# Gate rows and their selector widened from 40 to 128 partitions

### Which function is being tuned?

```python
router_logits = x @ w_gate.T
topk_vals, topk_idx = jax.lax.top_k(router_logits, TOP_K)
router_weights = jax.nn.softmax(topk_vals.astype(jnp.float32), axis=-1).astype(x.dtype)
gates = jnp.zeros((T, E), x.dtype).at[jnp.arange(T)[:, None], topk_idx].add(router_weights)
hmid = jax.nn.gelu(jnp.einsum('th,eih->tei', x, w_fc), approximate=False)
y = jnp.einsum('tei,ehi->teh', hmid, w_proj)
out = jnp.einsum('teh,te->th', y, gates)
```

### Which lines change?

`g_t` and `one_r` get 128 partitions in place of 40 (GR). `one_r` is filled from the first 8 columns of the identity over all partitions, and its rows 32 to 39 are then overwritten with ones on their diagonal, as before. GpSimd writes zeros to `g_t` once. VectorE still writes only the 40 rows. The gate product takes all 128 rows of both.

```diff
-        one_r = sb("one_r", NE, F32R, GR)
+        one_r = sb("one_r", NE, F32R)
...
-        g_t = sb("g_t", N2, F32R, GR)
+        g_t = sb("g_t", N2, F32R)
...
                         last = nc.tensor.matmul(F[:, e * w:(e + 1) * w],
-                                                one_r[:, 2 * m + e:2 * m + e + 1].to_broadcast([GR, P]),
+                                                one_r[:, 2 * m + e:2 * m + e + 1].to_broadcast([P, P]),
                                                 g_t[:, ss[0] * T:ss[0] * T + w], start=True, stop=True)
...
-                nc.vector.tensor_copy(one_r[0:LO_ROW, :], ident[0:LO_ROW, 0:NE]).then_inc(const_dve, 1)
+                nc.vector.tensor_copy(one_r[:, :], ident[:, 0:NE]).then_inc(const_dve, 1)
+                dve.wait_ge(const_dve, 6)
                 nc.vector.tensor_copy(one_r[LO_ROW:GR, :], ident[LO_ROW:GR, LO_ROW:GR]).then_inc(const_dve, 1)
                 dve.wait_ge(const_dve, 7)
...
-                    nc.vector.tensor_copy(g_t[:, c], F[0:GR, c]).then_inc(gate_copied, 1)
+                    if g == 0:
+                        dve.wait_ge(const_pool, 4)
+                    nc.vector.tensor_copy(g_t[0:GR, c], F[0:GR, c]).then_inc(gate_copied, 1)
...
                     nc.gpsimd.memset(vx[:, :], 0.0).then_inc(const_pool, 1)
+                    pool.wait_ge(ld_const, 16)
+                    nc.gpsimd.tensor_scalar(g_t[:, :], const[:, 0:N2], 0.0, 1.0, ALU.mult, ALU.mult).then_inc(const_pool, 1)
```

### Where does the old version spend its time?

The page is one execution under the profiler, slowest core; times in us unless marked ns, Lnnn a source line. Parts: engine busy times, 40 slices in busy tenths (PEclk is TensorE's granted clock), DMA queues, the critical chain, the costliest instruction groups (busy, mean ns, idle before and its releaser), DMA issues.

```text
span 370.9 us, 8508 instructions; the slowest of 8 cores (360.5 to 370.9 us)
## 1 busy us (share of the span) xinstructions
PE 331.2 (89%) x2864; PEld 297.6 (80%) x2864; DVE 238.8 (64%) x981; ACT 214.1 (58%) x703; POOL 119.9 (32%) x129
## 2 busy tenths in 40 slices
PE   0278699999899999999899999998998998999994
PEld 0277589897897879889788999997887887888894
DVE  1566577675756597576677754857466768876734
ACT  2345366683667277566736985566459645964400
POOL 2233122431234233442412533532333553262112
PEclk9869969999999999999999999999998999999679
DMA  7967764656320124242011042150000000000000
GB/s 180 279 205 168 222 201 141 180 179 153 108 69 1 58 79 134 83 135 58 3 59 57 31 139 63 40 161 0 2 2 1 2 3 1 30 2 1 30 0 28
DMA packets 20055, 30.45 MB, mean 82 GB/s; under 512 B 2230, under 2 KB 9910, under 8 KB 20014
## 3 DMA queue, kind: packets, MB, share of 16 engines
q1 hardware_dynamic: 20014, 29.93, 27.6%
HBM read 19.96 MB, written 9.96 MB: 81 GB/s over the span
## 4 chain that ended last, share of the span: by engine, by line
PE 63%; issue 9%; DVE 7%; DMA 7%; ACT 5%; POOL 5%; SPq 3%; DVEq 0%; POOLq 0%
PE ps_f L544 10%; PE ps_f L545 9%; PE ps_f L546 9%; PE ps_t L747 7%; PE ps_s L732 7%; PE ps_mo L589 4%; DMA vx<-in_wk 4%; PE ps_mo L575 3%; POOL prob L1282 3%; PE ps_av L770 3%; ACT prob L871 3%; PE ps_av L776 3%; PE ps_f L630 2%; DMA bias<-bias_scratch 2%; PE ps_s L575 2%
## 5 line engine op out<-in xcount | busy, mean ns | idle before, releaser
L871 ACT ACTIVATE prob<-prob,low 128x128 f32<-128x128 f32 x256 | 99.7, 391 | 66.5 <-DVE low L1182 66.1
L1282 POOL TENSOR_TENSOR prob<-prob,inv 128x512 f32<-128x512 f32 x64 | 67.9, 1061 | 166.3 <-DVE inv L1191 166.2
L1202 DVE COPY prob_t<-ps_t 128x512 f32<-128x512 f32 x64 | 43.9, 686 | 27.1 <-PE ps_t L747 26.8
L871 ACT ACTIVATION_READ_ACCUMULATOR prob<-prob,low 128x1 f32 x256 | 47.9, 187 | 0.0
L747 PE MATMUL ps_t<-const,prob 128*128 128x128 f32 x256 | 41.5, 285 | 5.1 <-POOL prob L1282 4.5
L1182 DVE CUSTOM_DVE_ANT_0 prob<-ps_s,bias 128x128 f32<-128x128 f32 x128 | 29.5, 286 | 15.5 <-PE ps_s L732 9.9
L747 PEld LDWEIGHTS ps_t<-const,prob 128*128 128x128 f32 x256 | 28.5, 142 | 13.1 <-POOL prob L1282 9.1
L1182 DVE CUSTOM_DVE_ANT_0 prob<-ps_s,const 128x128 f32<-128x128 f32 x128 | 29.3, 285 | 5.0 <-PE ps_s L732 4.9
L589 PE MATMUL ps_mo<-wp_s,at 128*128 128x256 f32 x128 | 29.4, 382 | 0.0
L1001 DVE TENSOR_TENSOR c_s<-ps_f,const 128x512 f32<-128x512 f32 x32 | 21.4, 683 | 8.4 <-PE ps_f L630 6.5
L630 PE MATMUL ps_f<-toep,r_st 120*128 120x256 f32 x64 | 14.8, 329 | 13.1 <-DVE r_st L989 9.2
(11 more groups left out here) (182 smaller groups left out, 931.7 us busy)
## 6 DMA issues: line engine op xcount, KB each, us to landing
bias_scratch<-c_s SPq DMA_DIRECT2D x32, 256.0 KB, 2.7
bias<-bias_scratch SPq DMA_DIRECT2D x32, 256.0 KB, 3.3
raw<-in_x_t SPq DMA_DIRECT2D x4, 256.0 KB, 3.9
at<-in_wv SPq DMA_DIRECT2D x2, 512.0 KB, 10.3
raw<-in_ctx_t SPq DMA_DIRECT2D x4, 256.0 KB, 3.2
wp_s<-in_wproj SPq DMA_DIRECT2D x1, 1024.0 KB, 11.1
x<-in_wfc_t SPq DMA_DIRECT2D x4, 256.0 KB, 3.6
xn<-in_x SPq DMA_DIRECT2D x4, 256.0 KB, 3.4
```

The lines of the kernel that those rows point to most:

```text
L871: nc.scalar.activation(p[:, h * T:(h + 1) * T], p[:, h * T:(h + 1) * T], ACT.Exp, bias=low[k % 2][:, h:h + 1], scale=-1.0, accum_out=total ...
L1202: nc.vector.tensor_copy(prob_t[k % 2][:, :], TP[:, :]).then_inc(prob_out[kind], 1)
L1282: nc.gpsimd.tensor_tensor(p, p, inv[k % 2][:, :].unsqueeze(2).to_broadcast([P, 4, T]), ALU.mult).then_inc(normed[kind], 1)
```

### What were the times without the change?

| | before |
|---|---|
| time, median of 3 | 372.44 us (372.2 to 376.37) |
| profiled execution, its time | 372.69 us |
| its span on the slowest core (core 2) | 370.9 us |
| spans of the 8 cores | 360.5 to 370.9 us |
| TensorE busy | 331.2 us, 89% |
| VectorE busy | 238.8 us, 64% |
| ScalarE busy | 214.1 us, 58% |
| GpSimd busy | 119.9 us, 32% |
| granted TensorE clock, mean of core 2 | 0.958 |
| chain that ended last | PE 63%, issue 9%, DVE 7%, DMA 7%, ACT 5%, POOL 5% |

### Did it help?

The kernel now needs 0.82% less time.

The time went from a median of 373.08 us to 369.56 us, 22 runs each. The ratio, over the runs in which no die was held at a lower clock, is 0.9918 with a 95% interval of 0.989 to 0.9946: about 3.1 us (2.0 to 4.1) fewer, faster beyond the measurement's noise and well inside 2%.

A forecast was written before the change was run, and what follows sets the result against it. TensorE, busy 89% of the span, was taken to set the pace around the gate products. Twenty pairs at 0.27 us made 5.4 us, of which 63% left 3.4 us, giving 369.0 us, range 365.3 to 372.9 us.

The forecast's parts named there:

- The extra time of a gate pair comes from two changes of mode, in and out: At the 40-row gate products on TensorE: the engine empties its pipe on the way in and out; 128 rows remove both.
- 0.27 us lost per pair: A gate pair between other TensorE products takes 0.63 us for three steps, against 0.36 us at 0.12 us each.
- Twenty pairs times 0.27 us, 5.4 us of TensorE time: The 40 gate products come as 20 pairs; their whole loss was put at 5.4 us of TensorE time.
- Some pairs stand beside split products or beside waits: Gate pairs beside products split anyway or beside waits: off the chain a gain fills idle time; no separate size given.
- 63% of it counts, TensorE's share of the chain: TensorE does 63% of the chain that ended last, so 3.4 us of the 5.4 us remain.
- In the last stage the pairs lie on the chain, 0.36 us each: Gate pairs of the last stage lie on the chain that ended last themselves, at 0.36 us each.
- GpSimd's write of zeros, estimated at 0.5 us and off the path: One added 128x256 write on GpSimd, busy 32% of the span: 0.5 us, at most 0.2 us on the path.
- The other side, that the broadcast stationary is what costs: At the gate products: the stationary, which stays, costs the extra time; nothing gained, first slot delayed, 373 us; no separate chance.

### Why was the prediction right?

The forecast was 369.0 us, 3.4 us fewer, within 2%; the change took off 3.1 us (2.0 to 4.1) and ended at 369.56 us. **The main cause: with 40 rows the gate products lay on the narrow side of a step between 64 and 72 rows, and on the way into and out of such products TensorE's next weight load was not ahead of its product. With zero rows up to 128 the pair between two full products takes 0.46 us in place of 0.85 us over four steps.** (Below, the two sides of the step are called modes, and a full product is one of 120 or 128 rows with a stationary as wide.) With the wide tiles and the write of zeros kept and 64 rows in the product, the ratio to the kernel before was 1.0022 (0.9986 to 1.0058); with 72 rows it was 0.9922 (0.9888 to 0.9957), the whole gain. The Trainium skill, "TensorEngine Tiling (Array Packing)", section "Key Properties", says "Mode switching requires drain", and its section "Available Configurations" has a row tiling of 64 rows and one of 32; the step between 64 and 72 rows agrees. The trace shows the load coming late, and doesn't show whether the array was drained.

- *The extra time of a gate pair comes from two changes of mode, in and out.* This held: with one product of each pair at 128 rows and the other at 40, the pair between full products still took 0.87 us; a cost per narrow product would have halved the loss. That the engine empties its pipe at each change stays a reading.
- *0.27 us lost per pair.* Too small for a pair between full products. The forecast's reading stopped at the first product behind the pair; the one after that came 0.22 us later in place of 0.11 us. The clean pair of 256 columns lost 0.39 us, one of 128 columns 0.28 us.
- *Twenty pairs times 0.27 us, 5.4 us of TensorE time.* This is the term that was mis-sized: about 3.0 us came of it. Between the same two products, by the medians over the cores that kept the full clock, the stretch with the four pairs of the first group (198.86 to 224.62 us before the change) fell from 25.76 to 24.85 us, by 0.9 us; the one with the four of the second group (277.09 to 288.83 us) took 10.64 and 10.66 us, no gain; the one with the four of the third group (322.05 to 329.65 us) fell from 7.62 to 7.43 us, by 0.2 us. With 72 rows the three stretches took 24.86, 10.65 and 7.43 us, and with 64 rows 25.75, 10.64 and 7.62 us. The 8 pairs of the last group gave about 1.9 us, step by step.
- *Some pairs stand beside split products or beside waits.* This was said, but only as a reason for a discount. In the first group the four pairs gave 0.33, 0.20, 0.39 and 0.00 us. What took the rest, there and in the later groups: score products of 64 rows, beside which the narrow gate products ran (0.02 us apart) and now don't (1.54 us before, 1.53 us after); another gate pair, with which a pair already shared one way in and one way out; and waits, as for ScalarE's GELU, 1.16 us before and 1.35 us after.
- *63% of it counts, TensorE's share of the chain.* The product came out at 3.4 us against 3.1 us measured by luck: a count of full pairs that was too high met a discount that isn't how the gain thinned out. The loss was at the pairs themselves, and what they did save was mostly kept: the first group's 0.9 us were still there 52 us later, just ahead of the second group's first pair (78.22 us from the same starting product before, 77.33 us after); of the third group's 0.2 us, 0.1 us was left at the last group (21.69 and 21.61 us). Between the second and the third group the time varied by 0.8 us from core to core with either kernel, so nothing can be said there.
- *In the last stage the pairs lie on the chain, 0.36 us each.* They all did, but 0.36 us held for three of the eight; the others showed 0.41 to 0.60 us each, some of them at half the clock. With 128 rows in the last group alone the time of the slowest core fell by 1.2 us (0.1 to 2.3), and the mean span of the 8 cores by 1.9 us (1.3 to 2.4), as by the steps of the traces.
- *GpSimd's write of zeros, estimated at 0.5 us and off the path.* This held. It took 0.41 us from 37.38 us on, and GpSimd's next work began at 40.25 us after 2.46 us of waiting for VectorE; with the write kept and the rows at 64, the time was that of before.
- *The other side, that the broadcast stationary is what costs.* It stayed in the changed kernel, and the loss was gone.

### What carries over to other kernels?

Look for products with 64 rows or fewer that stand alone in a stream of full ones, and read the distance from start to start over four steps, up to the second product behind. If it is more than the same steps take among full products, pad the operands with zeros until they are above 64 rows; here 72 were enough, and the added rows cost no TensorE time. (Products with a narrow stationary, 128x32, show the same late start, 0.21 us; padding those was not tried.) Count only what stands between full products: beside others of the same mode a narrow product may run in parallel, and padding gives that up; beside a wait the gain goes into the wait. Do not mix full and narrow products where several stand in a row: every change between them is paid, and the kernel with one of each in every pair was slower than the one with narrow pairs throughout.

### What did the runs show that was not expected?

- The step lies between 64 and 72 rows and is whole: 0.86 us and 0.48 us over the same four steps.
- A gate product of 40 rows and a score product of 64 rows ran side by side, 0.02 us apart, without being arranged to. The Trainium skill, "TensorEngine Tiling (Array Packing)", section "Key Properties", says that different tiles can load and multiply in parallel; the trace agrees.
- One narrow product among full ones is as dear as two: 0.87 us for the pair of one full and one narrow product, 0.85 us for the narrow pair; and the kernel made of such mixed pairs was 0.6% slower than the one with narrow pairs throughout.
- What was saved on TensorE was the same on every core to 0.05 us (25.75 to 25.76 us before and 24.83 to 24.88 us after, for the stretch with the first group's four pairs), while the time of the slowest core scattered by over 1 us from run to run.
